# A relational graph network on one core: unit numbers loaded earlier, one-hots ahead of product copies

### What does this kernel compute?

```python
def _rgcn_layer(x, W, root, bias, src, dst, seg):          # seg = edge_type * N + dst
    agg = segment_sum(x[src], seg, num_segments=8 * N)     # N = 6250, dst sorted
    agg = agg.reshape(8, N, -1)
    return einsum('rnd,rde->ne', agg, W) + x @ root + bias

h = x
for l in range(2):
    h = relu(_rgcn_layer(h, weights[l], roots[l], biases[l], src, dst, seg))
h = sigmoid(_rgcn_layer(h, weights[2], roots[2], biases[2], src, dst, seg))
out = layernorm(x + h)
```

### What does the change do?

VectorE's `one_hots` calls `units()`, which reads the stretch's unit numbers from `bplan` into registers, before `before()` (the sum) and no longer after the product copies; it makes the first unit's one-hots ahead of `after_first()` (the product copies and the copy of h_t). The root product's copy leaves `empty_products` for a function of its own, which is called right behind the sum. ScalarE stores the last two stretches' counts after all stores of h and of products at the end of layer 0. The rest rewrites constants and their set-up for other sizes: here MANY is 17 as before, BUILT is 49 and there is no "plain" run in layer 0; of the 16 small window operations at the start some differ in number.

```diff
-    MANY = (UNITS - BATCH * (T - KT)) // BATCH
+    MANY = max(0, UNITS // BATCH - (T - KT))
+    BUILT = KT + UNITS // BATCH - MANY
...
             for l in range(L):
                 walk(act, l, item)
-                if l == 0:
-                    flush(T - 2, None)
-                    flush(T - 1, None)
                 if l < L - 1:
                     h_store(l, T - 2, TILE[l][T - 2])
                     next_store(l, T - 3, TILE[l][T - 3])
                     h_store(l, T - 1, TILE[l][T - 1])
                     next_store(l, T - 2, TILE[l][T - 2])
                     next_store(l, T - 1, TILE[l][T - 1])
+                if l == 0:
+                    for s in (T - 2, T - 1):
+                        if s < BUILT:
+                            flush(s, None)
...
                 second = dve.snap(first + 2)
+                builders = units() if units else ()
+                parts = max(1, len(builders))
                 before()
                 quad(first, first, chunk, used, t, dst_t)
+                if builders:
+                    builders[0][0]()
                 after_first()
-                builders = units() if units else ()
-                parts = max(1, len(builders))
                 for i in range(parts):
-                    if builders:
+                    if builders and i:
                         builders[i][0]()
...
-            def empty_products(n):
+            def empty_root(n):
                 dve.wait_ge(r_stored, n * 16)
                 dve.wait_ge(r_ready, n + 1)
                 V.tensor_copy(rstage[:, :], ps_root[0]).then_inc(r_taken, 1)
+
+            def empty_products(n):
                 for half in range(2):
...
                     if not isinstance(s, int) or s >= 1:
                         next_h(l, s - 1)
+                    if not isinstance(s, int) or s >= 2:
+                        empty_root((l + 1) * T + (s - 2))
...
                 next_h(l, T - 1)
+                empty_root((l + 1) * T + T - 2)
                 after_products(l, T)
+                empty_root((l + 1) * T + T - 1)
                 empty_products((l + 1) * T + T - 1)
```

More of the change, by code:

```diff
@@ L103, in runs @@
                 made.append(("tile", j, j, j + 1))
-            made.append(("build", 2, KT, KT + MANY))
-            made.append(("build", 1, KT + MANY, T))
+            made += [run for run in (("build", 2, KT, KT + MANY), ("build", 1, KT + MANY, BUILT),
+                                     ("plain", None, BUILT, T)) if run[2] < run[3]]
             return made
@@ L393, in stages_before @@
         def stages_before(s):
-            n = s - KT
+            n = min(s, BUILT) - KT
             return max(0, 2 * n if n <= MANY else n + MANY)
@@ L660, in after_one @@
                         flush(s - 2, g)
-                    elif kind == "build" and s - 2 >= KT:
+                    elif l == 0 and isinstance(s, int) and KT <= s - 2 < BUILT:
                         flush(s - 2, None)
@@ L726, in _ @@
             V.tensor_scalar(base[:, :], node_no[:, :], float(P), None, ALU.mult)
+            V.tensor_scalar(unit_key[:, :], node_no[:, 0:UNITS], float(PAIR * COUNT), None, ALU.mult)
             V.tensor_scalar(v["some"][:, :], part_no[:, :], float(KT + MANY), 2.0, ALU.is_lt, ALU.mult)
-            V.tensor_scalar(xv["some"][:, :], part_no[:, :], float(XPARTS.count(8)), 4.0, ALU.is_lt, ALU.mult)
-            V.tensor_scalar(xv["many"][:, :], part_no[:, :], float(XPARTS.count(8) + XPARTS.count(4)), 2.0, ALU.is_lt, ALU.mult)
-            link(V.tensor_scalar(xv["share"][:, :], part_no[:, :], float(XWINDOWS - XPARTS.count(1)), 1.0, ALU.is_lt, ALU.add))
+            link(V.tensor_scalar(xv["least"][:, :], part_no[:, :], 0.0, float(XPARTS[-1]), ALU.mult, ALU.add))
             V.tensor_scalar(v["least"][:, :], v["some"][:, :], 2.0, None, ALU.add)
-            link(V.tensor_tensor(xv["same"][:, :], xv["some"][:, :], xv["many"][:, :], ALU.add))
-            V.tensor_tensor(xv["least"][:, :], xv["same"][:, :], xv["share"][:, :], ALU.add)
-            V.tensor_scalar(unit_key[:, :], node_no[:, 0:UNITS], float(PAIR * COUNT), None, ALU.mult)
+            for w in range(XWINDOWS - 1):
+                if XPARTS[w] > XPARTS[w + 1]:
+                    link(V.tensor_scalar(xv["some"][:, :], part_no[:, :], float(w + 1), float(XPARTS[w] - XPARTS[w + 1]),
+                                         ALU.is_lt, ALU.mult))
+                    link(V.tensor_tensor(xv["least"][:, :], xv["least"][:, :], xv["some"][:, :], ALU.add))
             link(V.tensor_scalar(part_1[:, :], part_no[:, :], 1.0, None, ALU.add))
```

### Where does the old version spend its time?

One profiled execution on the slowest core, in us unless ns is written; L12 is line 12 of the kernel. 1 busy time (PEld: TensorE's weight loads), 2 busy tenths in 40 slices (PEclk: granted clock), 3 DMA queues, 4 the chain that ended last, 5 costly groups with the idle time before them and its releaser, 6 DMA issues.

```text
span 6163.6 us, 96948 instructions
## 1 busy us (share of the span) xinstructions
PE 5118.0 (83%) x16394; PEld 3020.7 (49%) x16395; DVE 2258.0 (37%) x5167; ACT 506.8 (8%) x1506; POOL 3923.8 (64%) x4072
## 2 busy tenths in 40 slices
PE   7999888888888888886789999998867788899665
PEld 4555444444444444443455555555544454455443
DVE  5111455554454444442233333334422222233333
ACT  2222100000000000000000000000000111111111
POOL 1554577665556555537777666667767777677676
PEclk9999988888888888888899999999988899999887
DMA  5554344444344444434566667755544556566343
GB/s 184 171 171 162 116 125 140 145 145 134 128 148 146 149 140 139 142 119 141 169 181 188 192 197 215 219 152 166 171 139 143 165 172 187 174 205 202 113 118 109
DMA packets 619556, 974.13 MB, mean 158 GB/s; under 512 B 198081, under 2 KB 443469, under 8 KB 619469
## 3 DMA queue, kind: packets, MB, share of 16 engines
q0 software_dynamic: 195072, 532.94, 29.8%
q10 hardware_dynamic: 410612, 428.87, 20.9%
q1 hardware_dynamic: 13785, 11.32, 0.6%
HBM read 728.76 MB, written 244.03 MB: 158 GB/s over the span
## 4 chain that ended last, share of the span: by engine, by line
PE 51%; POOL 20%; issue 14%; DMA 4%; DVEq 4%; DVE 4%; ACTq 3%; ACT 1%; POOLq 0%; SPq 0%
PE bank L1172 21%; POOL gath L483 20%; PE bank L1112 14%; PE bank L1271 8%; PE bank L1240 4%; DMA gath<-ytab,rowslot 3%; PE bank L1105 2%; DVE key_hot L979 2%; DVEq L373 1%; PE bank L1252 1%; DVEq L977 1%; ACTq L342 1%; ACTq L608 1%; DMA gath<-in_x,rowslot 1%; DVE low_hot L977 1%
## 5 line engine op out<-in xcount | busy, mean ns | idle before, releaser
L483 POOL DMA_INDIRECT gath<-ytab,rowslot x3744 | 3615.0, 966 | 1844.4 <-issue 1089.0
L1172 PE MATMUL bank<-gath,hot 128*128 x9328 | 2635.5, 434 | 599.0 <-SPq L461 507.9
L1172 PEld LDWEIGHTS bank<-gath,hot 128*128 128x128 f32 x9328 | 1906.7, 214 | 1307.3 <-issue 1022.2
L872 DVE SCALAR_TENSOR_TENSOR hot<-node_no,base,dst_t 128x256 f32<-128x256 f32 x2142 | 1022.1, 486 | 1992.8 <-PE bank L1172 1952.6
L1112 PE MATMUL bank<-w_sb,h_t 128*128 128x512 f32 x2352 | 1036.9, 594 | 0.0
L1271 PE MATMUL bank<-dense 128*128 128x512 f32 x1568 | 707.8, 606 | 33.0 <-DMA dense<-htab 33.0
L1112 PEld LDWEIGHTS bank<-w_sb,h_t 128*128 128x128 f32 x2352 | 449.3, 191 | 502.6 <-issue 481.6
L1240 PE MATMUL bank<-key_hot,low_hot 128*128 x1136 | 333.5, 402 | 328.0 <-DVE key_hot L979 315.9
L571 ACT COPY rowslot<-rows_t x936 | 181.1, 193 | 4589.4 <-PE bank L1172 3959.4
L483 POOL DMA_INDIRECT gath<-in_x,rowslot x320 | 306.0, 956 | 371.6 <-ACT rowslot L552 283.7
L1271 PEld LDWEIGHTS bank<-dense 128*128 128x128 f32 x1568 | 298.4, 194 | 396.9 <-issue 356.8
(11 more groups left out here) (208 smaller groups left out, 1057.7 us busy)
## 6 DMA issues: line engine op xcount, KB each, us to landing
ytab<-ystage ACTq DMA_DIRECT2D x294, 512.0 KB, 3.6
gath<-ytab,rowslot POOLq DMA_INDIRECT x3744
dense<-atab ACTq DMA_DIRECT2D x56, 1024.0 KB, 6.9
atab<-dense ACTq DMA_DIRECT2D x64, 784.0 KB
dense<-atab ACTq DMA_DIRECT2D x56, 768.0 KB
dense<-htab ACTq DMA_DIRECT2D x56, 512.0 KB, 8.3
dense<-htab ACTq DMA_DIRECT2D x56, 384.0 KB
rtab<-rstage ACTq DMA_DIRECT2D x147, 128.0 KB
```

What stands on the lines that cost most here:

```text
L483: pool.indirect_dma_start(out=gath[:, i, :], out_offset=None, in_=table, in_offset=bass.IndirectOffsetOnAxis(ap=rowslot[:, i:i + 1], axis= ...
L872: V.scalar_tensor_tensor(hot[:, 2 * j:2 * j + 2, :], node_no[:, :].unsqueeze(1).broadcast_to([P, 2, P]), base[:, ds(row, 1)], given[:, col ...
L1172: made = mm(acc[:, 0:D], lhsT=hot[:, i, :], rhs=gath_flat[:, ds(of[i], D)], start=False, stop=False)
```

### How long did it take before?

| | |
|---|---|
| time, median of 3 | 6147.15 us (6138.27 to 6148.37) |
| profiled execution | 6165.71 us, span 6163.6 us |
| TensorE busy | 5118.0 us (83%) |
| GpSimd busy | 3923.8 us (64%) |
| VectorE busy | 2258.0 us (37%) |
| chain that ended last | TensorE 51%, GpSimd 20%, issue 14%, DMA 4%, VectorE's sequencer 4%, VectorE 4% |
| TensorE, 706 to 2770 us (layer 0's build stretches) | 1707.85 us busy of 2064; granted clock 0.86 |
| GpSimd there | 1197.79 us busy |

### Did it help?

Run time went down by 4.8%.

The changed kernel takes 5851.82 us (median of four runs, 5849.18 to 5852.69) against 6146.74 us before (median of four): ratio 0.9522, 95% interval 0.9506 to 0.9539, so 295 us less, where 183 were forecast. Its profiled execution spans 5850.5 us; the one of before spanned 6163.6 us and took 6165.71, some 19 us over its own median, so that sums over the two traces come to 313 us.

The account below looks back on a forecast made before the run. TensorE was taken to set the pace in layer 0's build stretches, except when waiting for the first unit's one-hots. Terms: 6147 - 162 (waits) + 19 (second quad) - 45 (clock) + 5 (count stores) = 5964 us, range 5905 to 6030.

Parts of the forecast that it names:

- layers 1 and 2: Later layers: they load no unit numbers, so their time was to stay unchanged.
- the waits: Layer 0's build stretches: TensorE's one-hot waits fall from 3.7 to 0.3 us (30 stretches) and 4.8 to 1.3 (17), 162 us.
- h, pushed back by the loads: Layer 0's build stretches: h_sb moves from 1817.04 to about 1819 us, in time with two units, barely with four.
- the clock: Layer 0's build stretches: a shorter gap leaves TensorE less often at the lower clock, some 1 us a stretch, 45 us saved.
- the loads: VectorE in build stretches: unit-number loads of some 1.6 to 2.7 us move ahead of the sum, while TensorE still multiplies.
- Starvation of the second quad: Layer 0's build stretches: product copies now ahead of the second quad cost perhaps 0.4 us each, 19 us in all.
- The count stores at the layer's end: Layer 0's end: two count stores now follow the last product stores, delaying the dense block behind them; 5 us added.

### Why was the prediction partly wrong?

**The main cause.** TensorE waited in every one of the 47 build stretches for the one-hots of the first unit, which stood behind product copies that cannot end before TensorE's last product, and behind the loads of the unit numbers that followed these copies. With these one-hots ahead of the copies TensorE's idle time in the stretches fell by 178 us, and, since it no longer stood still there, it was granted a clock of 0.95 and not 0.86 and did the same work in 131 us less. Together that is 309 us of the 313 between the two traces; the measured times differ by 295. With the one-hots alone put back behind the copies the kernel took 6023.0 us; with the loads of the unit numbers alone put back behind the first quad it took 5842.0 us, as fast as the whole change.

**Right: where and in which direction.** The prediction placed the gain in layer 0's build stretches, at the wait for the first one-hots, and left layers 1 and 2 alone. The stretch from layer 1's first dense block to the end changed by 5 of 3371 us, with the same TensorE time to 0.1 us.

**Right in kind, too small: the waits.** It forecast 162 us less waiting for one-hots: 3.4 us in each two-unit stretch, 3.7 less 0.3, and 3.5 in each four-unit one, 4.8 less 1.3. Measured are 191.7 us less. The 3.7 was read from one two-unit stretch; the mean of the 30 was 3.99, and none of it is left. In the four-unit stretches the wait fell from 4.78 to 0.59 us on average. The forecast that h, pushed back by the loads, would come in time with two units and barely with four held: in a two-unit stretch h was done at 1703.1 us and its transposes began at 1705.8, in a four-unit one h and the root copy ended at 1608.0 and the transposes began at 1608.2.

**The step that failed: the clock.** It put "some 1 us a stretch, 45 us" on the lower clock behind the gap, and named no row for it; 1 us is about what a first unit's eight counting multiplications lose, four in 1.49 us where later ones took 1.05. Measured are 131 us, 2.8 us a stretch (3.2 with two units, 2.1 with four), and the quads carry most of it: 69 us, the counting 50, the closing of the units 13. The trace of the kernel before had shown that the quads can be slow too: in the four-unit stretch 32 matmul records of the quads at 912 us took 9.65 us, where 32 took 8.14 at 1830 us. Its mean clock of 0.86 over all the build stretches, between the two levels of 1.2 and 2.4 GHz, puts about 28% of 2064 us, some 12 us a stretch, at the lower one (an estimate), so the loss was not a matter of the first microsecond behind the gap. The Trainium skill, "TensorE: Matmul & The Clock Gate", section "HAM oscillation — how this bites in real kernels", describes a kernel in which a wait in each tile takes the clock down anew, so that the cost is paid per tile. This case agrees: before, the granted clock was below full in each of the 47 stretches, 0.77 to 0.97; after, it was 1.00 in 26 of them, and the work took 131 us less.

That this is the clock and not the new order of the work is shown by the kernel before, in its old order, with its wait filled by multiplications that nothing reads: the time of TensorE's other work in the build stretches fell by 123.5 us (8 of them in a two-unit stretch, 10 in a four-unit one) and by 171 us (14 and 18), the clock rose from 0.86 to 0.95 and 0.96, and the kernel became 76 and 49 us faster although it does more.

**Misplaced, without harm to the sum: the loads.** The prediction let the early loads carry part of the gain. With the one-hots left behind the copies, the rest of the change gained 129 us; once the one-hots are ahead, it makes no difference to the time where the loads stand. Their size was too low: estimated at 1.6 and 2.7 us a stretch, as the idle time less 0.9 us of loop entry, they measured some 2.2 and 3.7, about the whole of that idle time (2.44 and 3.58); with the loads gone from there and the one-hots still behind the copies, the idle time ahead of the first one-hots was nil, so no run shows the 0.9.

**Small terms.** Starvation of the second quad by the product copies was put at 19 us; the idle time ahead of all quads rose from 27.4 to 36.0 us, 8.6. The count stores at the layer's end were put at 5 us, and layer 1's first dense block waits 17.84 us for 12.82, 5.0 more; the two stores take 4.59 us of ScalarE's queue ahead of that block's loads, and no run moved them alone.

The sum of the terms was 183 us. Against the measured terms it was 86 us short on the clock, 30 on the waits and 10 on the second quad. With the idle time's 178 us for the waits and the second quad together, 131 for the clock and the same 5 for the count stores it would have been 304, near the traces' 313 and, as the profiled execution of before ran 19 us above its median, a little over the 295 measured.

### What carries over to other kernels?

Where one engine makes what the critical engine waits for, and also clears up behind it, put the making first: clearing up that has to wait for the critical engine's last result must not stand ahead of what that engine needs next. When a recurring wait of TensorE is closed, price the clock as well as the wait, from the granted clock of the whole stretch and from how long the same instructions take in stretches with and without the wait, not from the first instructions behind it. And before moving register loads, see whether they still stand on the path of that wait: with the one-hots ahead of the copies their place was worth nothing here (5842 against 5852 us), with the one-hots behind the copies the early loads, with the rest of the change, gained 129 us.

### What did the runs show of the hardware?

In this kernel the clock did not come back in proportion to the idle time that was removed. With 87 us of TensorE's idle time gone (the loads early, the one-hots still behind the copies) the granted clock of the build stretches rose from 0.86 to 0.89 and TensorE's work there became 36 us shorter; with 178 us gone (the whole change) it was 0.95 and 131 us. The first wait of a two-unit stretch was 3.99 us on average before, 1.75 with the one-hots behind the copies and nil after the change, and the granted clock was 1.00 in none, in 4 and in 26 of the 47 stretches. And multiplications whose result nothing reads, put into the wait, made the kernel before faster, by 76 us for 190 us of them; with 326 us of them, which ran past the wait, it was 49 us.
